# Router softmax over two chosen experts by Tanh, bank counts in place of marker memsets, and new orders of turns

### What is the reference?

```python
x = x + mamba_both_directions(ln(x))
x = x + moe0(ln(x))              # 8 experts, top 2, exact Gelu
x = x + linear_attention(ln(x))
x = x + moe0(ln(x))              # the same weights
x = x + retention(ln(x))
x = x + experts1(ln(x))
x = x + latent_attention(ln(x))  # causal
x = x + experts1(ln(x))          # the same weights

def experts1(x):
    out1 = layernorm(x + attention(x))
    router_probs = softmax(out1 @ Wr)            # over 8 experts
    top_g, top_i = top_k(router_probs, 2)
    top_g = softmax(top_g)                       # a second softmax, over two
    acc = 0
    for e in range(8):
        sel = top_i == e
        msk = any(sel)
        h = gelu(out1 * msk @ We1[e] + be1[e])   # exact
        acc += (h @ We2[e] + be2[e]) * sum(top_g * sel)
    return layernorm(out1 + acc)
```

### What was edited?

In the second kind of router the weights of the two chosen experts, a softmax over two probabilities p, become 0.5 (1 + tanh(p - m)), where m is half the sum of the two. The selection mask is scaled by 0.5, so that its product with the probabilities sums to m; the largest probability, the second Exp, the sum and the reciprocal go. ScalarE's second activation is Tanh and raises a count of its own. The memsets that only raised a count go, and TensorE waits for the drain counts of the banks instead. The strings of turns of all five engines are new from near their starts; the last lines of ScalarE's, which hold the routers of both `experts1` stages, stand in the diff. Their routers are the 2s and 3s of the lines shown.

```diff
 TURNS "scalar", lines 4 and 6 (of 6):
-        "010010123110231101001101110101111100000001010010010101010100000111111011100001111011000001100101010110010101010101010101"
+        "010010123110213000100100111111111011110111101100000001000010000100000001111110000001111111100101010110010101010101010101"
...
-        "03102011001001013210101001110100101111000100111010001111110010011100000",
+        "12310021310010110011100011000000011101100110110011110001011111010000110",
...
 router_v:
             yield from c.after(v.tensor_reduce(sel, pairs(s, 0), AXX, ALU.add))
+            if again:
+                yield from c.after(v.tensor_scalar(sel, sel, 1.5, 0.5, ALU.is_lt, ALU.mult))
+                yield from c.after(v.tensor_tensor(wt, p, sel, ALU.mult))
+                yield from c.after(v.tensor_reduce(whole(s), wt, AXX, ALU.add))
+                v.tensor_tensor(wt, p, per_expert(whole(s)), ALU.subtract).then_inc(c.raises("weighed"), 1)
+                yield
+                v.wait_ge(c.sem("shared"), c.nth("shared"))
+                v.scalar_tensor_tensor(wt, wt, 1.0, sel, ALU.add, ALU.mult).then_inc(c.raises("weighed"), 1)
+                return
             yield from c.after(v.tensor_scalar(sel, sel, 1.5, None, ALU.is_lt))
-            if again:
-                yield from c.after(v.tensor_reduce(top(s), p, AXX, ALU.max))
-                v.tensor_tensor(wt, p, per_expert(top(s)), ALU.subtract).then_inc(c.raises("weighed"), 1)
-                yield
-                v.wait_ge(c.sem("exped"), c.nth("exped", 2))
-                yield from c.after(v.tensor_tensor(wt, wt, sel, ALU.mult))
-            else:
-                yield from c.after(v.tensor_tensor(wt, p, sel, ALU.mult))
+            yield from c.after(v.tensor_tensor(wt, p, sel, ALU.mult))
             yield from c.after(v.tensor_reduce(whole(s), wt, AXX, ALU.add))
             yield from c.after(v.reciprocal(whole(s), whole(s)))
             v.tensor_tensor(wt, wt, per_expert(whole(s)), ALU.mult).then_inc(c.raises("weighed"), 1)
 router_s:
                 a.wait_ge(c.sem("weighed"), c.nth("weighed", 2))
-                a.activation(weight(s), weight(s), ACT.Exp).then_inc(c.raises("exped"), 1)
+                a.activation(weight(s), weight(s), ACT.Tanh).then_inc(c.raises("shared"), 1)
 project_t:
-            for k in (c.lanes() if steps[c.pos - 1][0] == "attended" else [c]):
-                pe.wait_ge(k.sem("context"), k.past("context"))
+            kind = steps[c.pos - 1][0]
+            if kind == "ret_out":
+                pe.wait_ge(c.sem("context"), c.past("context"))
+            elif kind == "linear":
+                pe.wait_ge(c.drained(0), c.fill_past(0))
+            else:
+                for k in c.lanes():
+                    pe.wait_ge(k.drained(3), k.fill_past(3))
 linear_t:
-            pe.wait_ge(c.sem("features"), c.nth("features", 3))
+            pe.wait_ge(c.drained(3), c.fill(3))
 linear_v, twice (features, then context), and attended_v once (context):
-            yield
-            v.wait_ge(c.drained(3), c.fill(3))
-            v.memset(ar(s, LS + 145, 1), 0.0).then_inc(c.raises("features"), 1)
```

More of the change, by code:

```diff
@@ L117 @@
     "moe0_out": {"var": 1, "rstd": 1, "added": 1, "bank0": 2, "bank3": 1},
-    "linear": {"features": 3, "activated": 1, "context": 1, "bank0": 2, "bank1": 1,
+    "linear": {"features": 2, "activated": 1, "bank0": 2, "bank1": 1,
                "bank2": 1, "bank3": 1},
@@ L137 @@
     "attend_turn2": {"multiplied": 4, "gathered": 1, "bank1": 8, "bank2": 1},
-    "attended": {"multiplied": 1, "gathered": 1, "context": 1, "bank3": 1},
-    "moe1_in": {"var": 1, "rstd": 1, "normed": 1, "exped": 2, "weighed": 3,
+    "attended": {"multiplied": 1, "gathered": 1, "bank3": 1},
+    "moe1_in": {"var": 1, "rstd": 1, "normed": 1, "exped": 1, "shared": 1, "weighed": 3,
                 "bank0": 1, "bank1": 1},
@@ L151 @@
     "sync":
-        "110100101010101101011000010110101101010101010010110",
+        "110101101010101001001011001011010100101011010101010",
     "vector":
-        "010101001010212101111020101010202233221313131110000002301010101011010110000101101011010111000100101111010101100001133133"
-        "101113130121213021012102101010101010103030320302020303013021222221100000110011001111111111111110111011000110010101010100"
-        "011100010000000000000111001011011010000111100100013313313311131313130131313121210121212121202023212222010000011001001010"
@@ L157 @@
[L157 to L160, removed]
@@ L161 @@
-        "111010100100000000100101110100010110000100100111101101101010000110001111111000010010111111101010101001333333032323333222"
-        "2222222332323212010101010101101111011000000",
-    "scalar":
-        "021101111000011010101011110210210300321302031231230023023010011011010101110100011110000000010111011010011110011001100101"
-        "302111010111000000110010101111111111111110000000000010001001013021111111111110100000000000000101111111110111000000000111"
-        "110100000000101110101010101000011110111010110100100110110100100101110101001101100100011001010101010101010101101001010101"
-        "010010123110231101001101110101111100000001010010010101010100000111111011100001111011000001100101010110010101010101010101"
-        "011010010101010101010110100010000100110101101010010101101010010101100101001111100011010101010101010100101011010101011101"
-        "03102011001001013210101001110100101111000100111010001111110010011100000",
@@ L170 @@
-    "tensor":
[L171 to L178, removed]
+        "010101001010121201111212103100202032320331111110000003112010101010010010110010110101010111000101010001011001010111133313"
@@ new lines @@
+        "313101131313012132310131013101310010101020202020202020102010202221010100001111011111110010011111101110110001101001101001"
+        "011100010000000000000110011110100010111001000133133133131013130120121013210101010101010101030302030302020221212222200101"
+        "000100010011110000101111111111110111001100011011101000000110101011101111111100101000000000000000000101111010001110001110"
+        "010001101101110101010101010101010101010101010101010101101010010101111111101000000000010010011011001000101000011101011110"
@@ new lines @@
+        "011100100001010011111111100111010000010101010110221232322323232323232323323331011101000001000000001000111110011010100100"
+        "100000000111111111111111110111001010011001110001010101110011100101101101011000000110011101000110101001010111000000101010"
+        "111110110110010011011101011110001010000110001101111010101000000110011101000001010101011022123232232323232323232332333100"
+        "0110110101011111011000000",
+    "scalar":
+        "021101111110100000011101211231031203003031023102313200202111000110101101001001000101111001000110011110010110011001100101"
+        "302111010110100001001111011111110001111111000000000001001001013021101011001001000001010111010000101111111111110000000111"
+        "011100000010001110101011010111100001000001010101101100010101101100010011101001001111100110101010101010101010110101010101"
+        "010010123110213000100100111111111011110111101100000001000010000100000001111110000001111111100101010110010101010101010101"
+        "011010010101010101010100011101111010101010010011101100010101101100010110110000011001010101010101010101101001010101010010"
+        "12310021310010110011100011000000011101100110110011110001011111010000110",
@@ new lines @@
+    "tensor":
+        "011011110000231111122303200303131230232300321212011011001100110011000011000011110011000011001111001100111000111000101001"
+        "011111110000001111110100000100100111110111111111000100111111111001100000000000001011010000001010110011111010000011101000"
+        "110001000100001100111110000001011111111111111111010100000000001111111101000000000100011100010110101010011011001100110110"
+        "101010110111000011000000010011101011010100010110110010100110101100101001111100110101001101001101001101001101001110110010"
+        "111000101001010101110100010010001111111011111101111110111111011100000100000010000001000000100000010000011010111111110000"
+        "000011111111111100010110011000111000110011011000110111001110000011001010110100110010110100110010110010110100111010001010"
+        "101011000011101111111001001001010010101110101000110101100101001101011000001100101011001011001011001011001011001011001011"
+        "100010100101010110011001011001111100000110000001000001111011101000110111001110111100001010111111001001000111011000",
@@ L179 @@
     "gpsimd":
-        "0101101023010101010110101100001011010110100100110010110001010111100010101010",
+        "0101110023110101010100100101100101101010100100110010110010100100011110100110",
 }
@@ L1428, in linear_v @@
                             rec.unsqueeze(3).to_broadcast([P, NL, H, HD]), ALU.mult).then_inc(c.drains(0), 1)
-            yield
-            v.wait_ge(c.drained(0), c.fill(0, 1))
-            v.memset(ar(s, LS + 145, 1), 0.0).then_inc(c.raises("context"), 1)
```

(3 more changed lines are left out.)

### What did one profiled run look like?

One profiled execution on the slowest core, in us unless ns is written; L12 is line 12 of the kernel. 1 busy time (PEld: TensorE's weight loads), 2 busy tenths in 40 slices (PEclk: granted clock), 3 DMA queues, 4 the chain that ended last, 5 costly groups with the idle time before them and its releaser, 6 DMA issues.

```text
span 790.5 us, 11939 instructions; the slowest of 8 cores (784.9 to 790.5 us)
## 1 busy us (share of the span) xinstructions
PE 626.8 (79%) x4080; PEld 421.7 (53%) x4080; DVE 452.4 (57%) x1496; ACT 437.8 (55%) x847; POOL 123.1 (16%) x102
## 2 busy tenths in 40 slices
PE   4687876767995699794876869997889787786997
PEld 2166765743774367573641127995532363115996
DVE  2952977878675877877675033118880379205214
ACT  3668999811651165231558857442127467894652
POOL 1710988922000000000000000001000000000000
PEclk9865999997896999796885998999967999798999
DMA  9920694400000000100000000000000000000000
GB/s 283 310 57 27 89 93 103 90 2 0 1 0 1 1 1 1 28 2 0 2 1 4 1 0 1 1 1 27 1 3 2 1 2 1 3 1 0 2 0 15
DMA packets 8371, 22.91 MB, mean 29 GB/s; under 512 B 936, under 2 KB 3384, under 8 KB 7928
## 3 DMA queue, kind: packets, MB, share of 16 engines
q1 hardware_dynamic: 6888, 10.11, 7.5%
q10 hardware_dynamic: 1424, 12.04, 4.7%
HBM read 21.60 MB, written 0.39 MB: 28 GB/s over the span
## 4 chain that ended last, share of the span: by engine, by line
PE 49%; DVE 18%; ACT 10%; issue 8%; POOL 8%; DMA 5%; ACTq 0%; DVEq 0%; SPq 0%; POOLq 0%
PE bank L2081 7%; PE bank L2068 7%; PE bank L1470 6%; POOL arena L811 6%; PE bank L1917 5%; ACT arena L1966 4%; DMA arena<-rows_dram 4%; PE bank L1204 3%; PE bank L1214 3%; DVE arena L1829 3%; PE bank L1893 2%; DVE arena L1178 2%; DVE arena L1792 2%; DVE small L436 1%; PE bank L1811 1%
## 5 line engine op out<-in xcount | busy, mean ns | idle before, releaser
L454 POOL TENSOR_TENSOR small<-small,mhalf 128x2 f32<-128x2 f32 x30 | 21.3, 713 | 590.2 <-DVE small L441 590.1
L1966 ACT ACTIVATE arena<-bank 128x1024 f32<-128x1024 f32 (+3 forms) x96 | 83.0, 923 | 15.2 <-PE bank L1897 8.6
L2097 ACT ACTIVATE arena<-bank,weights 128x256 f32<-128x256 f32 x128 | 56.7, 475 | 46.5 <-PE bank L2068 45.9
L811 POOL TENSOR_TENSOR arena<-arena 128x1024 f32<-128x1024 f32 x32 | 74.7, 2364 | 42.8 <-DVE arena L804 37.2
L804 DVE TENSOR_TENSOR_SCAN arena<-arena,bank 128x1024 f32<-128x1024 f32 x32 | 71.1, 2271 | 12.2 <-PE bank L751 10.9
L2068 PE MATMUL bank<-arena,weights 128*128 128x256 f32 x256 | 70.8, 406 | 1.4 <-ACT arena L2097 1.4
L2081 PEld LDWEIGHTS bank<-weights,arena 128*128 128x128 f32 x512 | 65.7, 191 | 4.0 <-issue 0.8
L1470 PE MATMUL bank<-arena,weights 128*128 128x256 bf16 (+1 forms) x480 | 61.3, 286 | 7.5 <-issue 3.0
L2081 PE MATMUL bank<-weights,arena 128*128 128x128 f32 x512 | 66.5, 274 | 0.6 <-DVE arena L2111 0.6
L2111 DVE SCALAR_TENSOR_TENSOR arena<-bank,arena 128x128 f32<-128x128 f32 x64 | 19.5, 346 | 80.7 <-PE bank L2081 80.6
L1941 DVE RECIPROCAL arena<-bank 128x16 f32<-128x16 f32 x12 | 3.1, 255 | 105.5 <-PE bank L1926 105.5
(11 more groups left out here) (324 smaller groups left out, 1194.6 us busy)
## 6 DMA issues: line engine op xcount, KB each, us to landing
arena<-rows_dram SPq DMA_DIRECT2D x32, 256.0 KB, 4.8
weights<-in_wts ACTq DMA_DIRECT2D x1, 6612.0 KB, 33.9
consts<-in_consts ACTq DMA_DIRECT2D x1, 1256.5 KB, 16.3
weights<-in_wts ACTq DMA_DIRECT2D x1, 1032.0 KB, 13.5
arena<-in_tables SPq DMA_DIRECT2D x8, 128.0 KB, 2.2
weights<-in_wts ACTq DMA_DIRECT2D x1, 960.0 KB, 10.5
rows<-in_rows ACTq DMA_DIRECT2D x1, 896.0 KB, 37.0
weights<-in_wts ACTq DMA_DIRECT2D x1, 609.0 KB, 7.5
```

Source lines behind the costliest of these rows:

```text
L811: g.tensor_tensor(BX(s, n), BX(s, n), CB(s, n).unsqueeze(1).to_broadcast([P, 2, T]), ALU.mult).then_inc(c.raises("state_c"), 1)
L1966: a.activation(quad_probs(s, kt, two, n), both_banks(s, 0, n), ACT.Exp, scale=SCORE_SCALE).then_inc(c.drains(1), 1)
L2097: a.activation(h1(s, e, j), lane_bank(s, j % 2), ACT.Gelu, bias=w("be1", e * 4 + j, 1)).then_inc(c.drains(j % 2), 1)
```

### What were the times without the change?

| | |
|---|---|
| time, median of 3 runs | 788.97 us (787.07 to 789.44) |
| the profiled execution: its time, span of its slowest core | 792.28 us, 790.5 us |
| spans of the eight cores | 784.9 to 790.5 us |
| TensorE busy, weight load busy | 626.8 us (79%), 421.7 us (53%) |
| VectorE, ScalarE, GpSimd busy | 452.4, 437.8, 123.1 us |
| chain that ended last, by engine | PE 49%, VectorE 18%, ScalarE 10%, issue 8%, GpSimd 8%, DMA 5% |
| granted TensorE clock, mean of each core | 0.851 to 0.880 |

### What did the forecast say?

TensorE was busiest (79%), but ScalarE was taken to set the pace at the routers. 2.56 us (less up to 1.28), 2.56 us and about 1 us were summed to 5 us, near 784.0 us, range 776.0 to 791.0.

### What happened to the run time?

The edit cost 0.78% of the run time.

The changed kernel took 796.65 us (median), beside 789.78 us for the kernel before: a ratio of 1.0078, 95% interval 1.0056 to 1.0100. It is slower by 0.78%, where 0.6% faster was forecast.

A forecast was written before the change was run, and what follows sets the result against it.

The forecast's parts named there:

- The order of turns, but for ScalarE's routers: New order in every stage: can't be priced by rows; mean taken as nothing, with several microseconds either way.
- Tanh needs no load behind Gelu: Second router softmax on ScalarE: Tanh runs after Gelu without a table load, so that softmax no longer exchanges tables.
- The loads' worth: Table loads on the chain in both `experts1` stages: a pair of 1.28 us each goes, 2.56 us per stage.
- Tanh also waits for VectorE's ranking: First `experts1` stage: Tanh may wait for VectorE's ranking steps, taking up to 1.28 us off the gain.
- handovers without memsets: Way into the projections: dropping the memset shortens it, about 1 us over all of them.
- The way to the other side: Scans or attention stages: one lane's step waits behind the other lane's, 793 us; slower by over 0.3% had chance 0.16.

### Why was the prediction wrong?

**The order of turns, but for ScalarE's routers, was counted as nothing; it was the main term.** The forecast priced the table loads and the handovers from rows and took the mean of the rest of the new order as nothing. With the same new code the kernel ran at 1.0078 of the time before in the new order, and at 0.9973 in the old one: the order costs about 1.05%, 8 us, more than the forecast gain of 5 us. On balance the loss lies ahead of the first softmax attention, since with the old order up to there and the new one behind it the ratio was 0.9955. By stage (median core of one profiled execution each), the new order against the old one, both with the new code: 2.0 us more up to the first expert layer, 0.6 in it, 4.7 in the second expert layer, 1.4 in the retention, then 4.2 less in the first softmax attention and 2.2 more behind that.

**Main cause.** The kernel is 0.78%, about 6 us, slower because of its new order, and the largest single piece, 4 to 5 us, is the start of the second expert layer (54.6 us before, 59.2 changed; 54.4 with the old order of just its first part put back, and the kernel then at 1.0028). That layer's router multiplies the tokens on TensorE, VectorE reduces the products and takes a root of them, and TensorE's experts wait for that root. Two things happen there. On VectorE the new order puts 16 of the other lane's reductions, before 4, between the steps of the leading lane's root, so the root takes 6.2 us in place of 4.3. TensorE, which has no product matmuls left to issue, stands idle for 2.8 us, where the longest hole was 1.5 us before. Behind that hole it runs at half clock (granted 0.52) for 10.2 us on all eight cores. With five useless matmuls in the hole, and the experts starting 1.3 us later still, the clock stayed full and the layer took 56.1 us. So at least about 3 of the layer's 4.6 us are the clock. That the rest is the experts' later start (9.6 us after the layer's start, before 6.6) is likely but not shown apart.

The Trainium skill ("TensorE: Matmul & The Clock Gate", section "What's actually happening") says that a gate halves TensorE's clock by how busy the engine has lately been; the run with the hole filled agrees with that, as it changed only what TensorE did in the hole.

**Tanh needs no load behind Gelu: right.** Eighteen loads became twelve, and both `experts1` stages now have one load each.

**The loads' worth, 2.56 us in each of these stages: mis-sized.** With the new code in the old order the first stage's last Gelu came 1.2 us earlier, not 2.6. In the new order, where the second stage's two pairs of loads went as foreseen, its last Gelu came 3.5 us earlier behind the first router matmul (59.8 to 56.2 us), but the stage became only 0.6 us shorter (69.3 to 68.7). TensorE sets the pace there: from the first router matmul to the stage's last matmul it was idle for only 1.1 us before and not at all after, and that stretch went from 63.5 to 62.8 us. In the first stage TensorE's idle time was 3.0 us before, 2.2 us with the new code in the old order and 1.7 us in the new one. Tanh also waits for VectorE's ranking now, as was allowed for (in the changed kernel's trace 0.31 us ahead of the first one). So loads that stand on the chain were worth little more than the idle time that they cost TensorE.

**About 1 us for the handovers without memsets: about right, but too small to see in the time.** From the last attention matmul to the projection's first one it took 1.05, 1.05 and 0.92 us in the three softmax attentions before, and 0.80 us in each after, on all eight cores and in either order: 0.6 us together. In the linear attention the projection's first matmul began 0.3 us or more behind the end of VectorE's last step before, on the first lane to get there, and 0.06 us after. All of the new code in the old order was worth 0.27%, 2 us, with an interval that reaches no change; the forecast for it and the routers' order was 5 us.

**The way to the other side was named in part.** The forecast said that new turns could put one lane's step behind the other lane's, in the scans or the attention stages, for 793 us. The kind was right, the place mostly not: the start, which holds the scans, became 1.9 us longer, but the three softmax attention stages became 4.4 us shorter together (273.1 to 268.7). The largest loss was at the router of the second expert layer, and the step from a hole on TensorE to a slower clock was left out.

Open: the retention took 47.8 us before and 51.0 changed. In the kernels that kept its old order the median core took 47.8 to 50.2 us, in those with the new one 50.9 to 51.0, so its share is about 1 to 3 us and its cause is not shown. The start of the kernel to the first expert layer took 186.7 to 188.2 us in the four profiled kernels with its old order and 188.7 to 190.2 in the four with the new one; why is not shown either. The median core's span grew by only 3.8 us in the profiled executions (786.3 to 790.1), as the profiled execution of the kernel before was slower than its median (792.28 beside 789.78 us).

### What carries over to other kernels?

A new order of steps is a change of its own and can outweigh the instructions saved: measure the new code in the old order and the new order apart, stage by stage. Look at what fills the holes of the engine that sets the pace: work of the other lane that is kept back, such as one product here, can be what holds TensorE's clock up while another engine finishes a serial chain. Useless matmuls in a hole of 2.8 us gave back 3 us of the layer although they delayed its experts. And before a load on the chain is priced at its length, add up the idle time of the engine that sets the pace in that stage: here 1.1 us, against 5.1 us of loads in the second `experts1` stage.

### What did the runs show of the hardware?

A hole of 1.4 to 1.5 us in the same place, at the router of the second expert layer, was followed by half clock on some cores only: none of eight in the kernel before and with the new code in the old order up to the retention, one of eight with the new code in the old order throughout, two with the old order of just that layer's first part put back, five with the old order from the linear attention's projection to the retention's end, each time for 6.8 us. The hole of 2.8 us was followed by it on all eight, in the new order (10.2 us) and with the new order in that part alone (6.8 to 13.7 us). So the same program can find its clock differently from core to core.

A table load took 1283 ns; it began about 0.02 us behind the activation ahead of it, and the next activation, where it waited for nothing else, 0.01 us behind the load. The Trainium skill ("ScalarE: Activation LUTs", section "What ACT_TABLE_LOAD costs") gives the same 1283 ns, and 2.66 us for a switch with a drain. Here the load at 478.74 us had its activation at 480.04, 1.30 us on, and the measurement decides.
